# Blocks turned by TensorE, attention and loading reordered, and int8 widened by POOL's transfers

### What is the reference?

```python
def reference(x, Wq, Wk, Wv, Wa, Wg, Wo, A_log, dt_bias, rms_w, w1, b1, w2, b2):
    # x (8, 4096, 1024) f32; 16 heads of 64; FFN width 4096
    xn = layernorm(x)
    return x + attn(xn) + ffn(xn)

def attn(x):
    q, k = l2norm(x @ Wq), l2norm(x @ Wk)      # per head
    v = x @ Wv
    dt = softplus(x @ Wa + dt_bias)
    alpha = exp(-exp(A_log) * dt)
    cum = cumsum(log(alpha + 1e-8))            # along the sequence
    scores = (q k^T) * where(causal, exp(cum_i - cum_j), 0)
    out = scores @ v
    out = out * rsqrt(mean(out^2) + 1e-6) * rms_w
    return (out * silu(x @ Wg)) @ Wo

def bitlinear(x, w, b):
    xn = x * rsqrt(mean(x^2) + 1e-6)
    s = 127 / clip(max|xn|, 1e-5)              # per row
    xq = clip(round(xn * s), -128, 127) / s
    sw = 1 / clip(mean|w|, 1e-5)
    wq = clip(round(w * sw), -1, 1) / sw
    return xq @ wq^T + b

def ffn(x):
    return bitlinear(gelu(bitlinear(x, w1, b1)), w2, b2)
```

### Which lines change?

- Stage A: XN, KT and the staging block STG are turned by TensorE against an identity into free halves of PSUM and copied out by VectorE, instead of transposing DMAs. Stage B: the four quarters of the widened gelu, the gated attention and the quantised x likewise, into the two halves of PYW's banks; VectorE and ScalarE copy out.
- The int8 of the gelu is widened to bf16 by four DMAs per chunk that POOL queues, not by VectorE.
- The quantisation of x moves from stage A (with its store to and load from DRAM) into stage B, one chunk ahead: ScalarE centres and rounds, VectorE takes the maximum (`top`) and widens (`turned`).
- Loading: 16 slots in place of 8 for the projection weights, the first 8 ahead of the constants; Wo's scaling and store and the first w1 pieces move into the first chunks; ScalarE's queue issues the constants.
- ScalarE's decay steps stand ahead of its copy of the attention output; VP has two buffers; the last state update is dropped. Stage B's first products no longer wait for all engines to end stage A.

Its core (PE's, VectorE's and ScalarE's stage B, and what orders them):

```diff
     def pool(e):
+        def cast(b, q):
+            e.wait_ge(s_hqi, 4 * b + q + 1)
+            if b:
+                e.wait_ge(s_t, 5 * (b - 1) + q + 1)
+            e.dma_start(out=HQB[:, q * 1024:(q + 1) * 1024],
+                        in_=HQI[b % 2][:, q * 1024:(q + 1) * 1024]).then_inc(d_hqb[q], 16)
+
         for c in range(NCH + 1):
             if c:
+                for q in range(4):
+                    cast(c - 1, q)
                 normed(c - 1)
...
     def pe(e):
+        def turn(dst, src, n, s):
+            for j in range(n):
+                m = e.transpose(dst[:, j * 128:(j + 1) * 128], src[:, j * 128:(j + 1) * 128], IDB[:])
+            m.then_inc(s, 1)
...
                 turned(PC, WQ, c, s_q)
+            if 0 <= a < NCH - 1:
+                e.wait_ge(s_kt, a + 1)
+                if o >= 0:
+                    e.wait_ge(s_ob, o + 1)
+                else:
+                    e.wait_ge(s_vb, c)
+                turn(PBT, KT[a % 2], 8, s_tk)
...
-                plain(PB, WV, c, s_v)
+                plain(PB, WV, c, s_v, (s_kz, a + 1) if a >= 0 else None)
+            if c + 1 < NCH:
+                e.wait_ge(s_xn, c + 2)
...
+                turn(PAT, XN, 8, s_tx)
...
-                plain(PA, WG, c, s_g)
+                plain(PA, WG, c, s_g, (s_xnt, c + 2) if c + 1 < NCH else None)
+                e.wait_ge(s_stg, c + 1)
...
+                turn(PTT, STG, 2, s_tl)
...
+        def turn_quarter(b, q):
+            e.wait_ge(d_hqb[q], 16 * (b + 1))
+            if q == 2:
+                e.wait_ge(s_hqfd, 2 * b + 1)
+            elif q == 3:
+                e.wait_ge(s_hqfa, 2 * b + 1)
+            elif b:
+                e.wait_ge(s_res, b)
+            turn(PYT[q % 2], HQB[:, q * 1024:(q + 1) * 1024], 8, s_t)
+
+        def turn_rows(c):
+            e.wait_ge(s_xqb, c + 1)
+            if c >= 2:
+                e.wait_ge(s_hqfa, 2 * (c - 1))
+            turn(PYT[1], XN, 8, s_tx)
+
         def quarter(b, q):
-            e.wait_ge(d_hqf[q], 16 * (b + 1))
+            e.wait_ge(s_hqfd if q % 2 == 0 else s_hqfa, 2 * b + q // 2 + 1)
...
         for c in range(NCH + 1):
             b = c - 1
             if c < NCH:
-                e.wait_ge(d_xqf[c % 2], 16 * (c // 2 + 1))
-                for pr in range(4):
-                    hidden(c, pr)
-            if b >= 0:
-                if b == 0:
-                    e.wait_ge(d_wo, 16 * 8)
+                e.wait_ge(s_xnt, NCH + c + 1)
+            for q in range(4):
+                if c < NCH:
+                    hidden(c, q)
+                if b >= 0:
+                    turn_quarter(b, q)
+            if b < 0:
...
+                turn_rows(1)
+            else:
                 if b:
                     e.wait_ge(s_yout, b)
                 quarter(b, 0)
+                e.wait_ge(s_atg, b + 1)
+                e.wait_ge(s_hqfd, 2 * b + 2)
+                turn(PYT[0], ATG, 8, s_t)
                 quarter(b, 1)
+                if c + 1 < NCH:
+                    turn_rows(c + 1)
                 quarter(b, 2)
...
+                e.wait_ge(s_atgf, b + 1)
+                if c + 1 < NCH:
+                    e.wait_ge(s_xnt, NCH + c + 2)
...
     def dve(e):
+        def rows(j):
+            e.wait_ge(s_tx, j + 1)
...
+            ps = PAT if j <= NCH else PYT[1]
+            e.tensor_copy(out=XNT[j % 2][:].rearrange("p k t -> p (k t)"), in_=ps).then_inc(s_xnt, 1)
...
+        def top(c):
+            rr = RRA[:, c:c + 1]
+            e.wait_ge(s_xm, c + 1)
+            bch.on(e.reduce_max(out=col["xmx"], in_=XM[:], axis=AX, apply_absolute_value=True))
...
+        def turned(c):
+            e.wait_ge(s_xq, c + 1)
+            e.wait_ge(s_tx, NCH + c)
+            e.tensor_copy(out=XN[:], in_=XQI[:]).then_inc(s_xqb, 1)
...
         for c in range(NCH + 1):
             b = c - 1
             first, last = c == 0, c == NCH
-            if not first:
-                cast(b, 0)
-                cast(b, 1)
             if not last:
-                if c:
-                    e.wait_ge(s_bch, bch.n)
+                e.wait_ge(s_bch, bch.n)
                 bias(c, 0)
             if not first:
-                cast(b, 2)
-                cast(b, 3)
+                evacuate(b, 0)
             if not last:
                 bias(c, 1)
                 largest(c, 0)
...
                 bias(c, 2)
+            if not first:
+                evacuate(b, 2)
+            if not last:
                 largest(c, 1)
                 bias(c, 3)
+                if c + 1 < NCH:
+                    top(c + 1)
                 largest(c, 2)
...
                 power(c)
                 largest(c, 3)
-            if not last:
                 scales(c)
+                if c + 1 < NCH:
+                    turned(c + 1)
+            if not first:
+                evacuate_att(b)
+            if c + 1 < NCH:
+                rows(NCH + c + 1)
             if not first:
                 finish(b)
...
     def act(e):
+            if c + 1 < NCH:
+                centred(c + 1)
             if not last:
                 gelu(c, 1)
+            if not first:
+                evacuate(b, 1)
             if not last:
                 gelu(c, 2)
                 gelu(c, 3)
+            if not first:
+                evacuate(b, 3)
+            if not last:
+                if c + 1 < NCH:
+                    rounded(c + 1)
```

More of the change, by code:

```diff
@@ L79, in build_program @@
     W2Q = sb("W2Q", [128, 32 * E], F8)
-    SXI = sb("SXI", [128, NCH])
+    X = [sb("X%d" % i, [128, E]) for i in range(2)]
+    XN = sb("XN", [128, E], BF16)
+    XNT = [sb("XNT%d" % i, [128, 8, 128], BF16) for i in range(2)]
+    MV = sb("MV", [128, 2 * NCH])
+    RSA = sb("RSA", [128, NCH])
+    RRA = sb("RRA", [128, NCH])
+    NMA = sb("NMA", [128, NCH])
+    A1ALL = sb("A1ALL", [128, NCH])
+    IDB = sb("IDB", [128, 128], BF16)
     Q2E = sb("Q2E", [128, NCH * 16])
@@ L106, in build_program @@
     CL10 = sbA("CL10", [128, 1])
[L107 to L110, removed]
     ST6 = sbA("ST6", [128, 12])
-    MV = sbA("MV", [128, 2])
-    FC = {n: sbA("f_" + n, [128, 1])
-          for n in ("xmx", "lnv", "rs", "m2", "l2", "r2", "t1", "ru", "qx")}
+    LNV = sbA("LNV", [128, 1])
     KT = [sbA("KT%d" % i, [128, E], BF16) for i in range(2)]
@@ L120, in build_program @@
     VB = [sbA("VB%d" % i, [128, E], BF16) for i in range(2)]
-    VP = sbA("VP", [128, E], BF16)
+    VP = [sbA("VP%d" % i, [128, E], BF16) for i in range(2)]
     GO = sbA("GO", [128, E], BF16)
@@ L157, in build_program @@
     HG = sbB("HG", [128, FF])
+    DUMPB = sbB("DUMPB", [128, E], BF16)
+    HMX = sbB("HMX", [128, 4])
+    HSS = [sbB("HSS%d" % i, [128, 4]) for i in range(2)]
+    bcoln = ["xmx", "tx", "ru", "qx", "mxh", "ssh", "m2h", "sqm", "r2h", "t1", "rm2"]
+    BCOL = {n: sbB("b_" + n, [128, 1]) for n in bcoln}
+    QS2 = [sbB("QS2_%d" % i, [128, 1]) for i in range(2)]
+    A2 = [sbB("A2_%d" % i, [128, 1]) for i in range(2)]
+    WO = sbB("WO", [128, 8192], BF16)
     HQI = [sbB("HQI%d" % i, [128, FF], I8) for i in range(2)]
@@ L232, in build_program @@
     s_enda = {n: sem("s_enda_" + n) for n in ("pe", "act", "dve", "pool")}
[L235 to L240, removed]
+    d_atb, d_gbb, d_y = (sem2("d_" + n) for n in ("atb", "gbb", "y"))
+    s_t = sem("s_t")
+    s_hqfd = sem("s_hqfd")
+    s_hqfa = sem("s_hqfa")
+    s_atgf = sem("s_atgf")
+    s_xm, s_qx, s_xq, s_xqb = sem("s_xm"), sem("s_qx"), sem("s_xq"), sem("s_xqb")
     s_ph = sem("s_ph")
@@ L247, in build_program @@
     s_hqi = sem("s_hqi")
-    s_hqb = sem("s_hqb")
+    d_hqb = [sem("d_hqb%d" % i) for i in range(4)]
     s_asq, s_ae, s_ar, s_rr, s_atn = (sem("s_asq"), sem("s_ae"), sem("s_ar"),
@@ L281, in build_program @@
     VB3 = [heads(t, 16) for t in VB]
-    VP3, M3 = heads(VP, 16), heads(M, 8)
+    VP3, M3 = [heads(t, 16) for t in VP], heads(M, 8)
     EX3 = heads(EX, 16)
+    KZ4 = KZ[:].rearrange("p f (a d) -> p f a d", a=4)[:, :, 0:4:3, :]
+    PAT, PBT = PA[:].bitcast(BF16)[:, 1024:2048], PB[:].bitcast(BF16)[:, 1024:2048]
+    PTT = PT[:].bitcast(BF16)[:, 256:512]
+    PYT = [PYW[:].bitcast(BF16)[:, i * 1024:(i + 1) * 1024] for i in range(2)]
     RD2 = RD[:].rearrange("p h i -> p (h i)")
@@ L298, in load_w, with load_p @@
             e.dma_start(out=WST[n % 2][:], in_=piece(n)[0]).then_inc(d_wst[n % 2], 16)
[L300 to L304, removed]
+        def load_p(n):
+            k, i = n // 8, n % 8
+            if k >= 2:
+                e.wait_ge(s_cast[i % 2], 4 * (k - 2) + i // 2 + 1)
+            dw = W4[k][0] if k < 4 else dWo
+            e.dma_start(out=slot(n), in_=dw[i * 128:(i + 1) * 128, :]).then_inc(d_stg[n % 16], 16)
         load_x(0)
+        for n in range(8):
+            load_p(n)
+        for n in range(8, 16):
+            load_p(n)
         load_x(1)
[L308 to L330, removed]
+        for n in range(16, 32):
+            load_p(n)
         for i in range(NCH + 2):
             c, a, o = i, i - 1, i - 2
```

(239 more changed lines are left out.)

266 lines of the change are left out of this document (123 added, 143 removed).

### What did one profiled run look like?

How to read it: one execution, slowest core, us unless ns; L and a number is a source line. 1 busy time by engine, 2 the same in 40 slices (tenths; PEclk the granted TensorE clock), 3 DMA queues, 4 the chain that set the end, 5 groups by cost and what they waited for, 6 DMA issues and landing times.

```text
span 1888.4 us, 38795 instructions; the slowest of 8 cores (1872.1 to 1888.4 us)
## 1 busy us (share of the span) xinstructions
PE 1656.1 (88%) x12452; PEld 930.0 (49%) x12548; DVE 1295.3 (69%) x2127; ACT 1035.7 (55%) x1559; POOL 591.5 (31%) x334
## 2 busy tenths in 40 slices
PE   0268888888888888975999999999999999999997
PEld 0246666666666666652444444444444444444443
DVE  3257678888777789773767676767676666767673
ACT  1356666666666666653545454645455555554542
POOL 2025555444554544551121212121212121212120
PEclk9579999999999999897999999999999999999999
DMA  5988887777887687755435353534344443444342
GB/s 151 328 214 185 183 204 174 183 179 175 205 207 183 166 199 182 169 124 162 110 93 117 90 112 91 117 90 112 93 109 97 105 101 101 101 101 101 101 101 56
DMA packets 380426, 267.69 MB, mean 142 GB/s; under 512 B 323456, under 2 KB 323584, under 8 KB 380096
## 3 DMA queue, kind: packets, MB, share of 16 engines
q1 hardware_dynamic: 375552, 256.67, 56.0%
q0 software_dynamic: 4672, 8.52, 1.5%
HBM read 143.35 MB, written 44.04 MB: 99 GB/s over the span
## 4 chain that ended last, share of the span: by engine, by line
PE 64%; DMA 12%; issue 8%; DVE 7%; ACT 5%; SPq 3%; POOL 1%; ACTq 0%; DVEq 0%; POOLq 0%
PE PY L702 24%; PE PH L693 23%; DMA scr_g<-GO 6%; PE PYW L727 6%; PE PB L540 6%; PE PA L540 4%; DVE X L757 1%; ACT WST L1115 1%; DMA B2BC<-b 1%; DVE W2Q L827 1%; DMA W1Q<-Wq 1%; ACT WI L1123 1%; DMA WST<-w2t 1%; SPq L341 1%; DVE PX L932 1%
## 5 line engine op out<-in xcount | busy, mean ns | idle before, releaser
L693 PE MATMUL PH<-W1Q,XQF 128*128 128x512 fp8e4 x2048 | 454.7, 383 | 22.3 <-DVE HG L963 12.2
L702 PE MATMUL PY<-W2Q,HQF 128*128 128x512 fp8e4 x2048 | 455.0, 380 | 6.4 <-DMA HQF<-HQB 6.4
L693 PEld LDWEIGHTS PH<-W1Q,XQF 128*128 128x128 bf16 x2048 | 201.8, 99 | 270.0 <-issue 33.4
L702 PEld LDWEIGHTS PY<-W2Q,HQF 128*128 128x128 bf16 x2048 | 200.9, 98 | 250.2 <-issue 10.2
L522 POOL TENSOR_TENSOR XB<-XRES,B2BC 128x1024 f32<-128x1024 f32 x32 | 75.0, 2343 | 764.9 <-DVE RES L1039 764.9
L1241 ACT ACT_TABLE_LOAD x32 | 41.1, 1283 | 290.6 <-DVE HG L963 290.6
L963 DVE SCALAR_TENSOR_TENSOR HG<-PH,A1ALL,B1BC 128x1024 f32<-128x1024 f32 x128 | 163.1, 1275 | 24.5 <-DMA B2BC<-b 20.7
L532 PE MATMUL PA<-XNT,WK 128*128 128x128 bf16 x2048 | 121.8, 221 | 48.7 <-ACT WK L1135 44.7
L1256 ACT ACTIVATE HQI<-HG,QS 128x1024 int8<-128x1024 f32 x128 | 136.5, 1136 | 45.7 <-DVE QS L1027 45.7
L1241 ACT ACTIVATE HG<-HG 128x1024 f32<-128x1024 f32 x128 | 134.7, 1053 | 46.7 <-DVE HG L963 46.4
L970 DVE TENSOR_REDUCE HMX<-HG 128x1 f32<-128x1024 f32 x128 | 155.5, 1214 | 6.1 <-ACT HG L1241 1.8
(11 more groups left out here) (164 smaller groups left out, 2478.6 us busy)
## 6 DMA issues: line engine op xcount, KB each, us to landing
WST<-w1t SPq DMA_DIRECT2D x64, 512.0 KB, 4.4
WST<-w2t SPq DMA_DIRECT2D x64, 512.0 KB, 4.4
X<-x SPq DMA_DIRECT2D x32, 512.0 KB, 6.2
XRES<-x SPq DMA_DIRECT2D x32, 512.0 KB, 4.7
y<-YOUT SPq DMA_DIRECT2D x32, 512.0 KB, 2.7
scr_xq<-XQI POOLq DMA_DIRECT2D x32, 256.0 KB, 2.4
QZ<-QT SPq DMA_DIRECT2D x64, 128.0 KB, 5.5
scr_g<-GO SPq DMA_DIRECT2D x32, 256.0 KB, 5.9
```

What stands on the lines that cost most here:

```text
L693: m = e.matmul(PH[pr % 2][:, ns * 512:(ns + 1) * 512], XQF[c % 2][:, kt, :], W1Q[:, lo:lo + 512], start=(kt == 0), stop=(kt == 7))
L702: m = e.matmul(PY[:, ns * 512:(ns + 1) * 512], HQF[:, kt, :], W2Q[:, kt * E + ns * 512: kt * E + (ns + 1) * 512], start=(kt == 0), stop=(k ...
```

### How fast was the old version?

| | before |
|---|---|
| time, median of 3 | 1898.87 us (1894.48 to 2080.8) |
| the profiled execution's own time | 1889.92 us |
| its span, slowest core | 1888.4 us |
| span of the 8 cores | 1872.1 to 1888.4 us |
| busy PE / DVE / ACT / POOL | 1656.1 / 1295.3 / 1035.7 / 591.5 us |
| DMA moved | 267.69 MB, mean 142 GB/s |

### Did it help?

Change in run time: +18.9%.

The changed kernel takes 2249.86 us (median of 4 runs, 2247.32 to 2266.88), the kernel before 1896.67 us beside it (median of 4, of which one, at 2080.8 us, ran in a slower state and is left out of the ratio): a ratio of 1.1887, 95% interval 1.1811 to 1.1964. It is 19% slower, and above the range of the prediction. The profiled execution has a span of 2245.8 us.

A forecast was written before the change was run, and what follows sets the result against it. From 900 us on TensorE was taken as the limit. 1899 + 90 (blocks) + 140 (wait for x) - 45 (loading) - 20 (attention) - 20 (first hidden product) = 2044, stated as 2040 us, range 1930 to 2105.

The forecast's parts named there:

- a wait of TensorE for the next x: Stage B, after the second output quarter: VectorE widens x only after the scales; some 4.3 us a chunk, about 140 us.
- gains ahead of stage B: Before stage B: loading should save about 45 us, the attention 20 us, an earlier first hidden product may save 20.
- TensorE is the limit in stage B: From 900 us TensorE is busy 299.48 of 300 us at full clock; added work or waits lengthen the kernel.
- 48 more blocks a chunk: Stage B: transposes moved from DMA queues to TensorE, 0.06 us a block, 2.8 us a chunk, about 90 us.
- 45 from loading: In 47 to 94 us, TensorE busy 10.22 us: loading through 16 slots should save about 45 us.
- 20 from the attention: L627 idles 124.0 us, nearly 80 after the head; KT's turn waits for the same PB copy, so 20 us credited.
- 20 from an earlier first hidden product: Ahead of stage B: an earlier first hidden product may save 20 us.
- its two other terms: Stage B's added costs: about 90 us for turned blocks and about 140 us for TensorE's wait for x.
- The opposite outcome named: VectorE through before TensorE arrives and attention losing all 80 us of idle: 1844 us; chance of faster 0.14.
- the 145 us of gains in its sum: Gains in the opposite outcome's sum: 45 us loading, 80 us attention idle, 20 us earlier first hidden product.

### Why was the prediction wrong?

The direction was right, and so was the step that carried it, a wait of TensorE for the next x; the size was not: 2040 us forecast, 2249.86 measured. What failed is the rest of the sum: it had no term for the lower clock that goes with such a wait (72 us), none for POOL's queue (69 us), and it took off 85 us for gains ahead of stage B, of which nothing was left when stage B began. The main cause of the slowdown is that the change put two waits into TensorE's stream in stage B, where TensorE had been busy all the time at full clock. They cost 204 us themselves (135.7 and 68.6), and about 72 us more through the lower clock that goes with them. With nothing but the order on VectorE, ScalarE and POOL altered so that neither wait arises, the kernel took 1959.84 us, and the granted clock in stage B went from 0.93 back to 1.00.

The loss of 11.30 us a chunk in stage B (30.95 to 42.25) goes into: 4.38 us waiting for x, 2.21 us waiting for the gelu, 2.39 us of turned blocks (33.34 - 30.95 us, measured with both waits taken away), and 2.32 us of clock, the remainder. Read another way, TensorE is busy 2.56 us a chunk longer than with both waits taken away, for the same instructions (35.90 against 33.34 us).

Step by step:

- *TensorE is the limit in stage B, so what is put on it or makes it wait lengthens the kernel.* Right: with a wait or a part of the blocks taken off TensorE there, every run became shorter.
- *48 more blocks a chunk, 90 us.* Right in kind, a little high: 2.39 us a chunk, 74 us over 31 chunks. With both waits taken away, returning 32 of the 48 to transposing DMAs brought the kernel from 1959.84 to 1908.46 us and gave back 1.54 us a chunk, 0.048 us a block. In the trace eight turns in a row add 0.45 us, though each is shown as 0.22 us long, because they overlap.
- *TensorE waits for the next x to be widened behind the scales, 140 us.* Right: 135.7 us, 4.38 a chunk. The forecast laid VectorE's chain after the fourth bias against what TensorE has left to do in that time. Its terms as written give 12 - 7.0 - 2 x 0.5 = 4.0 us a chunk, 128 us over 32 chunks, and not the 4.3 and 140 that it names, so a little of the agreement is luck. In the chunk of the changed kernel that starts at 1403 us the widening starts 10.72 us after the fourth bias, as put down, and takes 0.69 us, not 1.2; TensorE's work covers 7.63 us of that, not 8.0. With the maximum, the rounding and the widening of x ahead of the scales that wait was gone and the kernel took 2078.09 us.
- *No term for POOL's queue.* This step was missing. The four widening transfers stand in POOL's stream behind the residual sum, which waits for the chunk before to end, so integers that are ready lie there: residual sum of the chunk before, POOL's sum of 2.35 us, queueing, 4.8 us to land, and TensorE's first turn is 2 us too early. It cost 68.6 us; with nothing but the four queued ahead of that sum the wait was gone and the kernel took 2173.77 us. The Trainium skill's page DMA: Bandwidth & Descriptors, section SWDGE vs HWDGE vs iDMA, says that a cast within a DMA can be issued from GpSimd alone. Every such transfer in this case's traces is on POOL's queue; by that rule POOL's stream is the only place for them. The fit in that page of the Trainium skill, section Anatomy of one DMA — SWDGE (gpsimd) path, is 2.0 us plus bytes/436e3 us; an estimate by it for 256 KB is 2.6 us. The traces show 2.3 us where the four are queued 1 us apart, and 6.2 us where they are queued in one burst: the measurement decides.
- *No term for the clock.* This step was missing too. The sum took every TensorE duration from stretches at full clock. With a gap of about 4 us in each chunk the granted clock of stage B was 0.93, a mean of its levels of 2.4 and 1.2 GHz, and the quarter product behind the gap took 4.97 us for 3.62. Each of the 29 waits for x from 930 us on has a fall of the clock to 1.2 GHz beside it, of the 31 shorter waits for the gelu (2.2 us on average) only 9.
- *Gains of 85 us ahead of stage B (45 from loading, 20 from the attention, 20 from an earlier first hidden product).* Wrong in the sum, right in one part: stage B's first residual sum starts at 928.4 us, before at 921.5. Loading did save what was forecast: the second chunk's small projection starts at 79.57 us, before at 126.90.

```profile
126.90 0.35 PE L581 MATMUL PT<-WAB,XNT 128*128 128x16 bf16 x8
```

```profile
79.57 0.35 PE L575 MATMUL PT<-WAB,XNT 128*128 128x16 bf16 x8
```

But from there to the last chunk's, 818.5 us before and 816.0 us after, the head start is lost, about 1.5 us a chunk. Nor did the first hidden product come earlier: it starts at 859.3 us, before at 860.1. Of the waits in 140 to 800 us the trace before has one of size, and after has two:

```profile
PE PT L627 <- ACT s_la L1172: 78.0, 28, 4.0
```

```profile
PE PB L533 <- ACT GO L1281: 44.5, 15, 10.7
PE PT L689 <- DVE LT L1016: 30.0, 14, 2.2
```

So the idle time of TensorE in the attention hardly fell (78.0 us, now 74.5): it moved to the turn of KT, which waits for ScalarE's copy out of PB, and to the copy of the turned staging block. The forecast did see the first of these and credited 20 us all the same. That copy of ScalarE in turn waits for the store of the gate to leave GO, the buffer that both go through; before, and after, in the same stretch:

```profile
ACT GO L1165 <- DMA scr_g<-GO: 28.5, 19, 2.7
```

```profile
ACT GO L1281 <- DMA scr_g<-GO: 55.8, 15, 11.4
```

TensorE's granted clock in this stretch is 0.92 where it was 0.94. On top come 18 more blocks a chunk in stage A, for which nothing was put down: by an estimate at 0.048 us each 0.86 us a chunk, 27 us over 31 chunks. How far each of these accounts for the lost head start was not tried by a run of its own and stays open; the four variants that were run leave stage A as it is and reach the last chunk's projection at 813 to 819 us.

Put together: 1897 + 74 (blocks) + 136 + 69 (waits) + 72 (clock) + 7 (up to stage B) = 2255 us against 2250 measured. The forecast's shortfall of 210 us is, to within 3 us, the two missing terms, 141 us, and the gains that did not arrive, 92 us, less 20 us that its two other terms were too high. The opposite outcome named, VectorE through in time, is what the reordered kernel shows; it too is not faster (1959.84 us), because the 145 us of gains in its sum (45, 80 and 20) did not come: there the first residual sum starts at 915.5 us, 6 us earlier than before.

### What carries over to other kernels?

Where one engine is busy all the time, draw up for each new wait of it two sums, what it still has to do before the wait and what the other side has to do before the signal, and do that for every in-order stream on that other side: here VectorE's, and POOL's with transfers queued behind a sum that had nothing to do with them. A wait on TensorE can be paid twice, once as the gap and again as a lower clock behind it: here 6.6 us of gaps a chunk came with 2.3 us of clock, so a work move whose blocks cost 2.4 us a chunk cost 11.3 us. The order of independent steps was worth 290 us here, and the work itself 74 us.

### What did the runs show of the hardware?

- The clock did not go with the sum of the waits. With both gaps in each chunk (4.4 and 2.2 us), and with the 4.4 us gap alone, the granted clock of 930 to 1800 us was 0.93; with a gap of 2.5 us alone (80.4 us over 32) 0.97, where 19 of the 29 waits from 930 us on had a fall to 1.2 GHz beside them; with neither 1.00.
- Turned blocks between the products, 48 a chunk, left the clock at 1.00 when there was no wait. The Trainium skill's page TensorE: Matmul & The Clock Gate, section Part 4: PE-mode transpose, measured about 275 ns for one 128x128 bf16 transpose within a kernel; the trace here shows 219 ns for each at full clock, and 0.45 us from the first of eight to the next product.
- VectorE's passes over 128x1024 that write bf16 from bf16 in PSUM or from int8 in SBUF took 0.69 us, where the forecast had put down 1.2 us for widening x; ScalarE's copy of the same block out of PSUM took 0.99 us.
- VectorE's widening slowed down while POOL computed. In the kernel before (shortest, median and longest in ns) the same pass from int8 to bf16 took 0.68 us in 66 of 128 cases, none of which overlapped an instruction of POOL; the other 62 all overlapped one and took up to 2.38 us.

```profile
L978 DVE CAST HQB<-HQI x128: 675/682/2379, 893.8 to 1861.4; 128x1024 bf16<-128x1024 int8 x128
```
